# An audio tower's residual kept in the token bank: eight groups of four sequences on one core

## The chip, the core and the metric

The kernel runs on one core of a Trainium2 chip. The core has a matrix engine (PE in the profile, with its weight loads in a row of their own, PEld), VectorE (DVE), ScalarE (ACT), GpSimd (POOL) and SyncE (SP, which here only starts transfers). The metric is the time in microseconds of one execution on the device, as a median of several runs.

## The reference

The input is 32 sequences of 750 frames with 8 channels. The reference computes:

```python
h   = patches(x) @ tok_W + tok_b                 # 32 x 92 tokens of 128 features
x1  = layernorm(h)
xn  = x1 / rms(x1) * ln_g
act = silu(xn @ uv_w.T + uv_b)                   # u (256), v (256), base (128)
q, k = rope(base * gamma + beta)
kern = square(relu((q @ k.T + w_bias) / sqrt(128)))
h   = h + x1 + (u * (kern @ v)) @ o_w.T + o_b    # this sum is h2 in the kernel
y   = layernorm(h)
y8, w8 = fp8(y / max|y|), fp8(weight / max|weight|)
out = h + (y8 @ w8) * scales
```

The maximum of |y| runs over all tokens, so the last product can't start before every group has its second layernorm.

## The kernel before

**Tiling.** A group is four sequences, 368 tokens; there are 8 groups, 0 to 7. Tokens stand on partitions in three tiles of 128 (the third overlaps the second), so a group's tokens fill 384 columns of one PSUM bank. There are eight banks.

**Steps.** Every engine runs its own program, written out by hand, in steps k = 0 to 7; instructions on one engine run in the order written, and semaphores (`wait`) tie the engines together. Step k mixes work of several groups. On PE it holds, in this order: `base_product(k+1)` (three matmuls), `scores(k)`, `tokens(k+3)` (the token embedding, six matmuls and a bias row), the v projection of group k+1 in two halves, the transposes of the normalised tokens of group k+2 (`xn`, line 516), the weighted sum `kern @ v` of group k in two halves (line 537; its halves are two banks, `kv_ps[0]` and `kv_ps[1]`), the u projection of group k+1, the output bias (line 561) and the output product of group k (line 566), and the transposes of the second layernorm of group k-1 (line 400). In step 0 the tokens of group 3 come ahead of `base_product(1)`, and `scores(0)` behind it.

**Around PE.** ScalarE evaluates the projections (`silu`), writes the normalised tokens `xn`, squares the scores and rounds the transposed tokens to a high part (`xnTh`). VectorE then takes the low part (`low_bits`, line 1105), without which the next step's base product can't start. VectorE also rotates (`rotate`, line 970, and `rotate_rest`, line 978), gates the weighted sum with u (`gate`, line 962), adds the attention's output to the residual (`join`, line 987, which writes `h2`) and keeps the statistics of both layernorms. GpSimd multiplies by cosines and sines (`pcos`, `psin`) and takes the powers.

**Residual.** h + x1 is one scale and offset of the tokens. ScalarE (`kept_residual`, line 666), or VectorE for groups 1 and 2 (`early_residual`, line 1076), writes it to `h2` in SBUF. The output product goes to a bank of its own, `so_ps`, which also holds the scores; so the scores of group k wait until the join of group k-1 has read that bank.

**Prologue.** Before step 0 the centred weights `wuvh` and `wuvl` are built in three parts (`low_weights`, line 911); the third part is read from bank 7. The largest entry of the last weight is found there too (`weight_maximum`, a matmul that spreads it, `weight_largest`).

**End.** The last group is joined by tile (`join_tile`, line 1036). Then come the last powers and the maxima (`largest`, line 1028), the global maximum, and the quantised product with its stores.

Of the kernel before, what the change touches and what calls it, by code (L numbers as in the profile page):

```python
# [23 lines left out]
ACT = mybir.ActivationFunctionType  # L24
# [5 lines left out]
D = 128  # L30
# [4 lines left out]
T = GB * S  # L35
# [20 lines left out]
def build(nc, patches, tok_w, uv_t, o_t, ffn_w, cols, rows, bias_t, consts, out):  # L56
    ctx = ExitStack()
    with ctx:
# [19 lines left out]
        biasT = sb("biasT", [S, S])  # L78

# [62 lines left out]
        h_ps, tr_ps, ring, kv_ps, so_ps = (bank[0], bank[4]), bank[1], bank[2:4], bank[5:7], bank[7]  # L142
        ffn_ps = (*ring, *kv_ps, *h_ps, tr_ps, so_ps)

        def sems(*names):
# [5 lines left out]
        row_in, col_in, con_in, bias_in = sems(  # L151
            "row_in", "col_in", "con_in", "bias_in")
# [6 lines left out]
        wmax_part, wmax_all, wexp_ready, wq_ready = sems("wmax_part", "wmax_all", "wexp_ready", "wq_ready")  # L159
# [17 lines left out]
        o_tile_ready, tile_joined, yn_part_ready = sems("o_tile_ready", "tile_joined", "yn_part_ready")  # L177
# [46 lines left out]
        FIRST, LOOP_TO = -3, 5  # L224

# [7 lines left out]
        def centred_ps(i):  # L233

            return (ring[1], kv_ps[0], so_ps)[i][:, 0:UV_PART[i][1] - UV_PART[i][0]]
# [5 lines left out]
        def tokens_bank(g):  # L241

            return kv_ps[1] if g.n == 2 else h_ps[g.par] if g.n < 2 else h_ps[(g.n + 1) % 2]

        def scores_bank(g):


            return h_ps[g.n % 2] if g.late() else so_ps

        def swapped_bank(g):  # L250

            return kv_ps[0] if g.first() else scores_bank(g)

        def out_bank(j):

            return (so_ps, h_ps[0], h_ps[1])[j]

        def yT_bank(g):

            return so_ps if g.last() else tr_ps  # L260
# [24 lines left out]
        def _(sp):  # L285
# [9 lines left out]
            sp.dma_start(wffn[:, :], ffn_w).then_inc(ffnw_in, 16)  # L295
            load_x(Group(0, 3))
            sp.dma_start(biasT[:, :], bias_t).then_inc(bias_in, 16)
            sp.dma_start(wo[:, :, :], o_t.rearrange("(c p) d -> p c d", p=128)).then_inc(wo_in, 16)

# [29 lines left out]
        def _(pe):  # L329
# [39 lines left out]
            def scores(g):  # L369
                if g.there():  # L370

                    if g.late():
                        pe.wait_ge(res_ready, min(g.n + 2, G))
                    else:
                        wait(pe, h2_ready, g.n)
# [6 lines left out]
            def transpose_output(g):  # L382

                if g.there():
# [6 lines left out]
                    if (g + 3).there():  # L391
                        wait(pe, low_ready, g.n + 4)
                    else:
                        wait(pe, low_ready, G)
                        if g.last():
                            pe.wait_ge(h2_ready, G)
                        else:
                            wait(pe, yT_ready, g.n)
# [4 lines left out]
            def residual(n):  # L403

                mm(ffn_ps[n][:, 0:NT * D], ident, h2[:, n * NT * D:(n + 1) * NT * D], start=True, stop=False)

            def output_by_tile(g):
# [7 lines left out]
                pe.wait_ge(h2_ready, g.n)  # L415
                pe.wait_ge(kern_ready, G)
                pe.wait_ge(res_ready, G)
                for j in range(NT):
                    mm(out_bank(j)[:, 0:D], ones2[:, :], row2[:, R_OB:R_OB + D], start=True, stop=False)
                pe.wait_ge(prod_ready, 2 * g.n + 1)  # L420
                part(0, 0)
                part(1, 0)
                pe.wait_ge(prod_ready, 2 * g.n + 2)
                part(0, 1).then_inc(o_tile_ready, 1)
                part(1, 1).then_inc(o_tile_ready, 1)
                part(2, 0)
                part(2, 1).then_inc(o_tile_ready, 1)

            def base_product(g):
                if g.there():  # L430
                    if g.first():
                        pe.wait_ge(rawl_ready, 1)
                    else:
                        pe.wait_ge(wuvl_ready, 3)
# [878 lines left out]
```

## Time and profile before

| | before |
|---|---|
| median of 3 runs | 101.25 us (101.24 to 101.42) |
| the profiled execution's own time | 101.74 us |
| its span in the trace | 99.9 us |
| PE busy | 89.1 us, 89% of the span |
| PEld busy | 80.2 us, 80% |
| DVE busy | 82.6 us, 83% |
| ACT busy | 63.6 us, 64% |
| POOL busy | 52.5 us, 53% |

The span runs from the first to the last recorded instruction; the execution's own time has some 1.8 us around it. Busy shares are averages over a prologue, eight steps and an end, whose limits differ. PE's matmuls overlap, so the time that one takes from its engine is the distance to the next one's start and not its own length.

### The profile page before, as it was taken

The page shows a single profiled execution, that of the slowest core. Times are in us where ns is not written, and L with a number is a line of the kernel's source. Part 1 is how long each engine was busy: PE and PEld are TensorE (multiplying, and loading weights), DVE is VectorE, ACT ScalarE, POOL GpSimd, SP SyncE. Part 2 cuts the span into 40 slices and gives each one's busy share as a digit, 9 for nine tenths or more (in the row PEclk, how much of TensorE's full clock was granted, in tenths as well). Part 3 has the DMA queues.
Part 4 walks back from the last instruction along what each step waited for, and adds up shares of the span by engine and source line. Part 5 has one row for each costly group of instructions (what it writes and reads, how often), then busy time and mean ns, then how long its engine had stood idle before and what let it go on. Part 6 is the DMA issues. An engine that isn't in the chain of part 4 may idle for free. (4 is left out here: it accounts for less than half of the span.)

```text
span 99.9 us, 2060 instructions
## 1 busy us (share of the span) xinstructions
PE 89.1 (89%) x663; PEld 80.2 (80%) x663; DVE 82.6 (83%) x282; ACT 63.6 (64%) x148; POOL 52.5 (53%) x62
## 2 busy tenths in 40 slices
PE   5982999799899999999999999899899999949950
PEld 2571898689799999999999999799799985628830
DVE  5699989699986986999698699489999987799930
ACT  3725878584384788499399758966836115897630
POOL 1587593308069838938975993891729154000000
PEclk9999999999999999999999999999999999999999
DMA  2970000041041005004201100300000000002694
GB/s 56 331 231 2 0 0 3 0 99 58 0 97 54 3 12 144 2 0 87 70 3 37 42 0 0 75 7 0 0 0 0 0 7 3 0 0 57 180 261 105
DMA packets 6332, 5.06 MB, mean 51 GB/s; under 512 B 817, under 2 KB 6193, under 8 KB 6322
## 3 DMA queue, kind: packets, MB, share of 16 engines
q1 hardware_dynamic: 5904, 4.74, 17.6%
q10 hardware_dynamic: 418, 0.20, 0.8%
q8 instruction: 5, 0.08, 0.3%
q14 instruction: 5, 0.04, 0.1%
HBM read 2.30 MB, written 1.51 MB: 38 GB/s over the span
## 5 line engine op out<-in xcount | busy, mean ns | idle before, releaser
L537 PE MATMUL bank<-kern,vv 92*128 92x92 f32 x128 | 15.6, 275 | 0.9 <-ACT kern L656 0.9
L537 PEld LDWEIGHTS bank<-kern,vv 92*128 92x128 f32 x128 | 14.9, 192 | 1.5 <-issue 1.5
L809 POOL TENSOR_TENSOR pcos<-base,con 128x368 f32<-128x368 f32 x8 | 7.8, 972 | 14.3 <-ACT base L635 14.3
L837 POOL TENSOR_SCALAR yn<-h,mv,rr 128x128 f32<-128x128 f32 x18 | 14.1, 798 | 1.0 <-POOL rr L827 1.0
L962 DVE SCALAR_TENSOR_TENSOR prod<-bank,uT 128x368 f32<-128x368 f32 x16 | 8.5, 534 | 5.2 <-PE bank L537 5.2
L635 ACT ACTIVATE uT<-bank 128x368 f32<-128x368 f32 x14 | 6.4, 475 | 9.2 <-PE bank L341 9.1
L827 POOL TENSOR_TENSOR rr<-powin,expo 128x3 f32<-128x3 f32 x8 | 7.2, 899 | 7.9 <-DVE powin L1009 7.9
L854 POOL TENSOR_TENSOR rr<-powin,expo 128x6 f32<-128x6 f32 x7 | 9.4, 1337 | 2.2 <-DVE powin L1099 2.2
L566 PE MATMUL bank<-wo,prod 128*128 128x128 f32 x84 | 10.5, 274 | 0.0
L566 PEld LDWEIGHTS bank<-wo,prod 128*128 128x128 f32 x84 | 10.4, 191 | 0.0
L635 ACT ACTIVATE vv<-bank 92x512 f32<-92x512 f32 x16 | 9.1, 588 | 0.9 <-PE bank L341 0.7
L818 POOL TENSOR_TENSOR psin<-bswp,con 128x368 f32<-128x368 f32 x8 | 7.9, 988 | 2.4 <-DMA bswp<-base 2.4
L339 PE MATMUL bank<-xnTh,wuvh 128*128 128x368 f32 x21 | 8.1, 387 | 0.5 <-DVE wuvl L911 0.5
L596 PE MATMUL bank<-wout,yq 128*128 128x128 f32 x48 | 6.6, 283 | 1.7 <-DVE yq L1241 1.6
L596 PEld LDWEIGHTS bank<-wout,yq 128*128 128x128 f32 x48 | 5.7, 191 | 2.9 <-ACT wout L777 1.9
L453 PE MATMUL bank<-wtok,xT 128*128 128x128 f32 x48 | 7.7, 301 | 0.4 <-DMA xT<-patches 0.3
L339 PE MATMUL bank<-wuvh,xnTh 128*92 128x256 f32 x28 | 8.0, 286 | 0.0
L453 PEld LDWEIGHTS bank<-wtok,xT 128*128 128x128 f32 x48 | 6.7, 208 | 1.6 <-DMA wtok<-tok_w 1.0
L341 PE MATMUL bank<-wuvl,xnTh 128*92 128x256 f32 x28 | 7.8, 280 | 0.0
L340 PE MATMUL bank<-wuvh,xnTl 128*92 128x256 f32 x28 | 7.8, 280 | 0.0
L378 PEld LDWEIGHTS bank<-qT,kT 128*92 128x92 f32 x64 | 6.0, 161 | 1.8 <-DVE h L987 1.2
L378 PE MATMUL bank<-qT,kT 128*92 128x92 f32 x64 | 6.9, 250 | 0.6 <-DVE h L987 0.3
(156 smaller groups left out, 243.2 us busy)
## 6 DMA issues: line engine op xcount, KB each, us to landing
xT<-patches SPq DMA_DIRECT2D x8, 184.0 KB, 2.9
bswp<-base SPq DMA_DIRECT2D x12, 92.0 KB, 2.2
out<-h SPq DMA_DIRECT2D x7, 128.0 KB, 1.9
wuv<-uv_t SPq DMA_DIRECT2D x1, 320.0 KB, 3.2
out<-h SPq DMA_DIRECT2D x1, 224.0 KB, 2.6
out<-h SPq DMA_DIRECT2D x2, 112.0 KB, 2.6
con<-consts SPq DMA_DIRECT2D x1, 156.0 KB, 3.6
wo<-o_t SPq DMA_DIRECT2D x1, 128.0 KB, 3.1
```

The source lines that it names most:

```text
L339: mm(to, w[0], x[0], start=first, stop=False)
L340: mm(to, w[1], x[0], start=False, stop=False)
L378: last = mm(per_batch(scores_bank(g)[0:S, :], b), per_batch(kT[g.par], b), per_batch(qT[g.par], b), start=True, stop=True)
L453: mm(ps[:, j * D:(j + 1) * D], xT[g.n % 4][:, t0:t0 + 128], wtok[:, :], start=(j == 0), stop=False)
L537: last = mm(per_batch(kv_ps[c], b), vv[g.par][:, b, c * 128:(c + 1) * 128], per_batch(kern[g.par], b), start=True, stop=True)
L566: last = mm(so_ps[:, j * D:(j + 1) * D], prod[g.par][:, c, t0:t0 + 128], wo[:, c, :], start=False, stop=(j == NT - 1 and c == 1))
L596: return mm(bank_[:, lo:lo + D], yq[q][:, t0:t0 + 128], wout[:, :], start=False, stop=stop)
L635: run(to, src, ACT.Silu, **kw).then_inc(silu_done, 1)
L818: nc.gpsimd.tensor_tensor(by_seq(psin[g.par][:, :]), by_seq(bswp[g.par][:, :]), every_seq(con[:, K_SIN:K_SIN + S]), ALU.mult).then_inc(p_r ...
L837: last = nc.gpsimd.tensor_scalar(yn[g.par][:, j, :], h2[:, (g.n * NT + j) * D:(g.n * NT + j + 1) * D], mv2[g.par][:, j, 0:1], rr2[g.par][: ...
L854: nc.gpsimd.tensor_tensor(rr1[g.par][:, :], powin1[g.par][:, :], expo[:, :], ALU.pow).then_inc(pow1_ready, 1)
L962: v.scalar_tensor_tensor(prod[g.par][:, c, :], kv_ps[c][:, 0:T], 1.0 / D, uT[g.par][:, c, :], ALU.mult, ALU.mult).then_inc(prod_ready, 1)
```

## The change

Four banks (0, 4, 1 and 7) now hold tokens in turn. The residual is written back into the token bank that it was computed from, the output product is added on top of it there, and the join reads that bank and adds the output bias from a tile in SBUF (`obias`, loaded once). So the bias matmul of line 561 is gone for groups 0 to 6. Scores go to bank 5 (`kv_ps[0]`) and no longer wait for a join; the tokens of group g wait for the join of group g-4 instead. The transposed tokens go to bank 6 (`kv_ps[1]`), which the second half of the weighted sum also uses: the transposes move between the two halves of the v projection, ScalarE's rounding moves ahead of its two v evaluations, `low_bits` moves ahead of the gates, and the second half of the weighted sum waits for it.

```diff
-        h_ps, tr_ps, ring, kv_ps, so_ps = (bank[0], bank[4]), bank[1], bank[2:4], bank[5:7], bank[7]
+        tok_ps, ring, kv_ps = (bank[0], bank[4], bank[1], bank[7]), bank[2:4], bank[5:7]
...
             def tokens(g):
...
-                    if g.n in (3, 4):
-                        before = {3: 0, 4: 1}[g.n]
-                        pe.wait_ge(xn_ready, before + 1)
-                        pe.wait_ge(res_ready, before + 1)
+                    if g.n == 3:
+                        pe.wait_ge(wuvl_ready, 3)
                     else:
-                        wait(pe, res_ready, g.n - 1 if g.n > 4 else 0)
+                        wait(pe, h2_ready, g.n - 3)
...
                     for half in range(2):
+                        if half == 1:
+                            transpose_tokens(k + 2)
                         ps = ring_use(g, 1 + half)
...
                     for c in range(2):
-                        if g.first() and c == 1:
-                            pe.wait_ge(xn_ready, 3)
-                            pe.wait_ge(res_ready, 3)
+                        if c == 1:
+                            wait(pe, low_ready, min(g.n + 3, G))
+                            wait(pe, yT_ready, min(g.n - 1, G - 3))
                         for b in range(GB):
                             last = mm(per_batch(kv_ps[c], b), vv[g.par][:, b, c * 128:(c + 1) * 128],
                                       per_batch(kern[g.par], b), start=True, stop=True)
                         last.then_inc(kv_ready, 1)
+                        if g.last() and c == 0:
+                            output_bias()
...
+                if k.n == WEIGHT_STEP:
+                    pe.wait_ge(wmax_part, 1)
+                    pe.wait_ge(prod_ready, 2 * k.n + 1)
+                    spread(kv_ps[0], wmag).then_inc(wmax_all, 1)
...
-                    to = so_ps[:, 0:NT * D].rearrange("p (j d) -> p j d", j=NT)
-                    mm(to, ones2[:, :], row2[:, R_OB:R_OB + D].unsqueeze(1).to_broadcast([128, NT, D]),
-                       start=True, stop=False)
...
             def join(g):
...
-                    v.tensor_tensor(h2[:, bass.ts(g.n, NT * D)], so_ps[:, 0:NT * D], h2[:, bass.ts(g.n, NT * D)],
-                                    ALU.add).then_inc(h2_ready, 1)
+                    if g.n == 0:
+                        dve.wait_ge(obias_in, 16)
+                    v.tensor_tensor(h2[:, bass.ts(g.n, NT * D)].rearrange("p (j d) -> p j d", j=NT),
+                                    tokens_bank(g)[:, 0:NT * D].rearrange("p (j d) -> p j d", j=NT),
+                                    obias[:, :].unsqueeze(1).to_broadcast([128, NT, D]), ALU.add).then_inc(h2_ready, 1)
...
                 low_bits(g + 1)
+                rotate_rest(g)
                 low_weights(2)
-                rotate_rest(g)
-                weight_largest()
...
                 first_variances(k + 3)
+                low_bits(k + 2)
+                if k.n == WEIGHT_STEP:
+                    weight_maximum()
                 gate(k, 0)
...
                 gate(k, 1)
-                low_bits(k + 2)
+                if k.n == WEIGHT_STEP:
+                    weight_largest()
                 rotate_rest(k + 1)
...
-                largest(k + -2)
                 join(k + -1)
+                second_statistics(k + -1)
                 gate(k, 0)
-                second_statistics(k + -1)
-                gate(k, 1)
+                for j in range(NT):
+                    gate_last_tile(j)
...
                 second_variances(k)
+                largest(k + -2)
```

Bank 7 held the third part of the centred weights; it is now the bank of group 3's tokens. That is why the tokens of group 3 wait for `wuvl_ready` 3. On PE, the start of step 0 was, with bank numbers as the program has them:

```order
L453 MATMUL bank0<-wtok,xT3 128x128 [waits x_in3,res_ready,xn_ready]
L458 MATMUL bank0<-row2,ones2 128x384
L339 MATMUL bank3<-xnTh1,wuvh 128x368 [waits silu_done,low_ready,wuvl_ready]
...
L378 MATMUL bank7<-qT0,kT0 92x92 [waits rope_ready]
...
L537 MATMUL bank5<-kern0,vv0 128x92 [waits kern_ready,silu_done]
...
L537 MATMUL bank6<-kern0,vv0 128x92 [waits res_ready,xn_ready]
```

And on PE the same place reads now:

```order
L451 MATMUL bank7<-wtok,xT3 128x128 [waits x_in3,wuvl_ready]
L456 MATMUL bank7<-row2,ones2 128x384
L337 MATMUL bank3<-xnTh1,wuvh 128x368 [waits silu_done,low_ready,wuvl_ready]
...
L378 MATMUL bank5<-qT0,kT0 92x92 [waits rope_ready]
...
L464 MATMUL bank6<-con,xn0 128x128 [waits xn_ready]
...
L538 MATMUL bank5<-kern0,vv0 128x92 [waits kern_ready,silu_done]
...
L538 MATMUL bank6<-kern0,vv0 128x92 [waits low_ready]
```

So everything in step 0 now stands behind a token product that waits for the third part of the low weights, and the second half of the weighted sum stands behind the low bits of group 2 (`xnTl0`, made from bank 6).

On VectorE, the end of the prologue and step 0 were:

```order
L1105 SCALAR_TENSOR_TENSOR xnTl1<-bank1,xnTh1 128x368 [waits xnT_ready]
L911 TENSOR_TENSOR wuvl<-bank7,wuvh 128x256 [waits wuvh_ready]
L978 SCALAR_TENSOR_TENSOR qT0<-psin0,col,qT0 128x368 [waits half_ready,p_ready]
L978 SCALAR_TENSOR_TENSOR kT0<-psin0,col,kT0 128x368 [waits half_ready]
...
L1054 TENSOR_TENSOR ssum<-bank7,biasT 92x368 [waits qk_ready,bias_in,setup]
...
L1099 TENSOR_SCALAR powin11<-mv11 128x3
L962 SCALAR_TENSOR_TENSOR prod0<-bank5,uT0 128x368 [waits kv_ready,silu_done]
...
L962 SCALAR_TENSOR_TENSOR prod0<-bank6,uT0 128x368 [waits kv_ready,silu_done]
L1105 SCALAR_TENSOR_TENSOR xnTl0<-bank1,xnTh0 128x368 [waits xnT_ready]
```

On VectorE the same place reads now:

```order
L1131 SCALAR_TENSOR_TENSOR xnTl1<-bank6,xnTh1 128x368 [waits xnT_ready]
L1001 SCALAR_TENSOR_TENSOR qT0<-psin0,col,qT0 128x368 [waits half_ready,p_ready]
L1001 SCALAR_TENSOR_TENSOR kT0<-psin0,col,kT0 128x368 [waits half_ready]
L925 TENSOR_TENSOR wuvl<-bank7,wuvh 128x256 [waits wuvh_ready]
L1080 TENSOR_TENSOR ssum<-bank5,biasT 92x368 [waits qk_ready,bias_in]
...
L1125 TENSOR_SCALAR powin11<-mv11 128x3
L1131 SCALAR_TENSOR_TENSOR xnTl0<-bank6,xnTh0 128x368 [waits xnT_ready]
L977 SCALAR_TENSOR_TENSOR prod0<-bank5,uT0 128x368 [waits kv_ready,silu_done]
```

The third part of the low weights moved behind the rest of the rotations, and the low bits of group 2 moved from behind both gates to the place behind the variances.

## Rows read from the trace of the kernel before

**Rows 1.** The page: busy time of each engine, share of the span, instructions.
```profile
PE 89.1 (89%) x663; PEld 80.2 (80%) x663; DVE 82.6 (83%) x282; ACT 63.6 (64%) x148; POOL 52.5 (53%) x62
```

**Rows 2.** Timeline of PE: base products of groups 2, 3, 4, 6, 7 (start, us, instruction).
```profile
25.94 0.41 PE L339 MATMUL bank<-xnTh,wuvh 128*128 128x368 f32 x1
...
34.92 0.41 PE L339 MATMUL bank<-xnTh,wuvh 128*128 128x368 f32 x1
...
43.45 0.41 PE L339 MATMUL bank<-xnTh,wuvh 128*128 128x368 f32 x1
...
60.52 0.41 PE L339 MATMUL bank<-xnTh,wuvh 128*128 128x368 f32 x1
...
68.59 0.42 PE L339 MATMUL bank<-xnTh,wuvh 128*128 128x368 f32 x1
```

**Rows 3.** Timeline of step 3, PE and DVE; brackets: idle before, and its releaser.
```profile
44.09 0.73 PEld L378 LDWEIGHTS bank<-qT,kT 128*92 128x92 f32 x8 [0.19 <-DVE h L987]
44.81 0.86 PE L453 MATMUL bank<-wtok,xT 128*128 128x128 f32 x6
...
47.40 0.20 DVE L1098 TENSOR_SCALAR powin<-mv 128x3 f32<-128x3 f32 x1
47.44 1.92 PE L537 MATMUL bank<-kern,vv 92*128 92x92 f32 x16
47.52 0.15 DVE L1099 TENSOR_SCALAR powin<-mv 128x3 f32<-128x3 f32 x1
...
48.58 0.54 DVE L962 SCALAR_TENSOR_TENSOR prod<-bank,uT 128x368 f32<-128x368 f32 x1 [0.90 <-PE bank L537]
...
49.99 0.53 DVE L1105 SCALAR_TENSOR_TENSOR xnTl<-bank,xnTh 128x368 fp32r<-128x368 f32 x1
...
50.23 0.33 PE L561 MATMUL bank<-row,ones 128*128 128x384 f32 x1
50.40 1.50 PE L566 MATMUL bank<-wo,prod 128*128 128x128 f32 x12
```

**Rows 4.** Timeline of step 5, whose scores wait for no join.
```profile
61.11 0.81 PE L378 MATMUL bank<-qT,kT 128*92 128x92 f32 x8
...
61.71 0.33 PE L339 MATMUL bank<-wuvh,xnTh 128*92 128x256 f32 x1
...
62.03 0.54 DVE L1054 TENSOR_TENSOR ssum<-bank,biasT 92x368 f32<-92x368 f32 x1 [0.20 <-PE bank L378]
```

**Rows 5.** Timeline of the prologue's end: low weights, rest of the rotations, base product 1.
```profile
17.36 0.41 DVE L911 TENSOR_TENSOR wuvl<-bank,wuvh 128x256 fp32r<-128x256 f32 x1
17.69 0.58 DVE L978 SCALAR_TENSOR_TENSOR qT<-psin,col,qT 128x368 f32<-128x368 f32 x1
...
17.82 0.44 PE L339 MATMUL bank<-xnTh,wuvh 128*128 128x368 f32 x1 [0.48 <-DVE wuvl L911]
...
18.20 0.59 DVE L978 SCALAR_TENSOR_TENSOR kT<-psin,col,kT 128x368 f32<-128x368 f32 x1
```

**Rows 6.** Timeline of step 0, PE, DVE and POOL.
```profile
19.87 0.54 DVE L1054 TENSOR_TENSOR ssum<-bank,biasT 92x368 f32<-92x368 f32 x1 [0.88 <-PE bank L378]
...
21.64 1.99 PE L537 MATMUL bank<-kern,vv 92*128 92x92 f32 x16 [0.15 <-ACT kern L656]
...
22.57 0.96 POOL L818 TENSOR_TENSOR psin<-bswp,con 128x368 f32<-128x368 f32 x1 [2.40 <-DMA bswp<-base]
22.72 0.83 DVE L1098 TENSOR_SCALAR powin<-mv 128x3 f32<-128x3 f32 x1
23.42 0.41 PE L339 MATMUL bank<-xnTh,wuvh 128*128 128x368 f32 x1
```

**Rows 7.** Timeline of the end: the first join by tile, the last power, a maximum.
```profile
80.92 0.52 DVE L1036 TENSOR_TENSOR h<-bank,h 128x128 f32<-128x128 f32 x2 [0.23 <-PE bank L412]
...
83.18 0.87 POOL L827 TENSOR_TENSOR rr<-powin,expo 128x3 f32<-128x3 f32 x1 [0.57 <-DVE powin L1009]
83.22 0.55 DVE L1028 TENSOR_REDUCE amax<-yn 128x1 f32<-128x384 f32 x1
```

More of the change, by code:

```diff
@@ L413, in part @@
                               start=False, stop=(c == 1))
-                pe.wait_ge(h2_ready, g.n)
-                pe.wait_ge(kern_ready, G)
-                pe.wait_ge(res_ready, G)
+                pe.wait_ge(prod_ready, 2 * g.n + 1)
                 for j in range(NT):
[L419 to L427, printed above, removed]
+                    part(j, 0)
+                for j in range(NT):
+                    pe.wait_ge(gate_tile, j + 1)
+                    part(j, 1).then_inc(o_tile_ready, 1)
             def base_product(g):
@@ L459, in tokens, with transpose_tokens @@
                        start=False, stop=True).then_inc(h_ready, 1)
+            def transpose_tokens(g):
+                if g.there():
+                    wait(pe, xn_ready, g.n + 1)
+                    wait(pe, yT_ready, g.n - 3)
+                    for j, t0 in enumerate(TILE):
+                        last = nc.tensor.transpose(kv_ps[1][:, t0:t0 + 128], xn[g.par][:, j, :], ident)
+                    last.then_inc(xt_ready, 1)
             def step(k):
@@ L464, in step @@
                     base_product(g)
+                if g.last():
+                    scores(k)
                 if g.first() or g.last():
@@ L553, in step @@
                         pe.wait_ge(wo_in, 16)
-                    wait(pe, kern_ready, g.n + 1)
-                    if g.late():
-                        pe.wait_ge(h2_ready, g.n)
                 if g.last():
@@ L674, in transposed_output, with high_part @@
                     run(yT[:, bass.ts(g.n, T)], yT_bank(g)[:, 0:T], ACT.Copy).then_inc(yT_ready, 1)
+            def high_part(g):
+                wait(act, xt_ready, g.n + 1)
+                run(xnTh[g.par][:, :], kv_ps[1][:, 0:T], ACT.Identity, bias=0.0 if g.first() else 1.0).then_inc(xnT_ready, 1)
             def magnitudes(g):
@@ L707, in step @@
                     scores_squared(k)
+                g = k + 2
+                if g.there() and not g.first():
+                    high_part(g)
                 g = k + 1
@@ L716, in step @@
                 g = k + 2
-                if g.there():
-                    if g.first():
-                        high_weights(0)
-                    wait(act, xt_ready, g.n + 1)
-                    run(xnTh[g.par][:, :], tr_ps[:, 0:T], ACT.Identity,
-                        bias=0.0 if g.first() else 1.0).then_inc(xnT_ready, 1)
+                if g.first():
+                    high_weights(0)
+                    high_part(g)
                 if k.n == -2:
```

136 lines of the change are left out of this document (75 added, 61 removed).

## The prediction

> **What bounds the kernel now.** I read the page first: PE is busy for 89% of the span and no other engine comes near it [rows 1]. Then I read PE's timeline from step to step. The base product that opens each step starts every 8.53 us from step 2 to step 4 (34.92 to 60.52 in three steps), after 8.98 us for step 1 and before 8.07 us for step 5 [rows 2]. Inside a steady step PE is idle in one place only: its weight load for the scores waits 0.19 us for the join on VectorE [rows 3]. So a steady step is as long as PE's list of matmuls and that wait, and it falls by what leaves this list. VectorE has slack in it: it waits 0.90 us for the first half of the weighted sum ahead of the first gate [rows 3]. In step 0 it is otherwise: PE waits for others there, for the low weights at 17.82 and for the squared scores at 21.64 [rows 5, 6], and what comes later there moves every step behind it. I therefore price the prologue, the steps and the end apart.
>
> **The steady steps.** The output bias takes the 0.17 us from 50.23 to 50.40 on PE [rows 3]; it goes, and the join that takes it over keeps its form, one operand in PSUM and one in SBUF. The scores no longer wait for the join: from the base product to the first matmul behind the scores it is now 1.36 us (43.45 to 44.81) with the wait and 1.19 us (60.52 to 61.71) in step 5, where no join is waited for [rows 2 to 4], so another 0.17 goes. The join is now waited for by the tokens, 1.19 us into the step. In step 3 the scores, right behind the join, started at 44.09, 0.64 into it [rows 2, 3], so a join as late as 0.5 us later would still be hidden. That leaves 8.53 - 0.34 = 8.19 us.
>
> Against this stands the new wait of the second half of the weighted sum for the low bits. Queued behind it on PE are the u projections, the output product and the next base product. The first half starts 3.99 us into the step (43.45 to 47.44), 3.82 without the 0.17, and half a weighted sum is 0.89 us (half of 21.64 to 23.42) [rows 2, 3, 6]; so PE asks at 4.71. VectorE ends its variances 4.22 us into the step (47.52 and 0.15) and the low bits take 0.53 [rows 3]: 4.75, and 4.80 with the 0.05 that a semaphore took from the end of the low weights (17.36 and 0.41) to PE's start at 17.82 [rows 5]. If VectorE comes earlier by the 0.17 that the scores gain, it is 4.63. The wait lies between 0 and 0.09; I take 0.03, since most of VectorE's work there follows the scores. The low bits themselves fill VectorE's 0.90 us of waiting, and cost 0.53 if that cover is gone. Steps last 8.22 us.
>
> **Step by step.** Step 1: 8.98 to 8.22, -0.76. Step 2: -0.31, but it takes over the spread of the weight's maximum. That is two matmuls of 128 columns on PE, and twelve of that size fill at most 1.50 us [rows 3], so 0.25 at most, and VectorE's two reductions of 128 columns, of which the first lies in the 0.90 us of waiting. I take +0.25, so -0.06. Steps 3 and 4: -0.31 each. Step 5 had no join to wait for, so only the bias goes, -0.17; step 6 is bound by the chain through the scores and the squares as before, and loses the bias too, -0.17. Together -1.78 us.
>
> **Step 0, where the loss is.** Bank 7 is read by the third part of the low weights, and VectorE now does that part behind the rest of the rotations. These two start 0.51 us apart (17.69, 18.20), so they now start at 17.36 and 17.87, the low weights at 18.38; they end at 18.79, and PE gets them at 18.84 [rows 5]. PE then has the tokens of group 3, 0.86 us [rows 3], where before they were done in the shadow of the wait. The base product of group 1 starts at 19.70 in place of 17.82, the scores 0.59 later (60.52 to 61.11) at 20.29, and VectorE adds their bias 0.92 later (61.11 to 62.03) at 21.21 in place of 19.87 [rows 2, 4, 6]. From there to the first variance VectorE's list is the same and took 2.85 us (19.87 to 22.72) [rows 6]: 24.06. It includes the residual of group 2, now written to PSUM and not to SBUF, which no row shows; I keep its price, with a fifth of a microsecond either way. The variances take 0.12 and 0.15 (47.40, 47.52), the low bits 0.53 [rows 3]: 24.86, 24.91 on PE. PE's first half of the weighted sum can start 1.77 us behind the biased scores (19.87 to 21.64) [rows 6], at 22.98, and is through at 23.87. So PE stands still for another 1.04 us. Behind it come the second half, 0.89, and what took 2.52 us before (23.42 to 25.94) less the bias, 2.35 [rows 2, 6]: base product 2 starts at 28.15 and not at 25.94, **+2.2 us**. The gates, the swapped half of group 1 (its transfer starts 1.88 us later with the base product) and the join lie inside these waits. Bounds: if the low bits were on time, +1.2; if the step went worse as in the collision below, +3.0.
>
> **The end.** By tile, the last gate lets PE's last products start sooner, but the output bias now stands between the two halves of the last weighted sum and pushes the second one back, and the three first halves of the output go ahead of the first second half. The first join by tile waited 0.23 us for PE [rows 7]; that wait bounds the gain, the three first halves (0.22 each by the twelve in 1.50 us [rows 3]) bound the loss at about the same. I take 0. The maximum moved behind the variances adds 0.55 us to VectorE's list right ahead of the next maximum; there the last power on GpSimd ends at 84.05 (83.18 and 0.87) while that maximum ended at 83.77 [rows 7], so 0.28 of it is covered and at most 0.27 remains. VectorE's own idle time ahead of 83.22 covers a part of that; I take +0.1, between 0 and 0.27. The new transfer of the bias tile and the later one of the weight are needed long after they land.
>
> **Sum.** +2.2 - 1.78 + 0.1 = +0.5 us. The trace's own execution took 101.74 us around a span of 99.9, half a microsecond over the median of 101.25; on its own time this is 102.25, on the median **101.75 us**. About 0.2% (0.2 us) is what a measurement of this kernel can tell from no change.
>
> **Rivals.**
> *The low bits of group 2 come in time in step 0.* Then PE's 1.04 us of waiting go and the steps win: 101.75 - 1.04 = 100.7, faster. For it speaks that VectorE's 2.85 us from the scores on contain work for later steps only. Against it speaks the order of its list, which puts all of it ahead of the low bits. It decides the sign once the wait is below 0.3 us. Chance 0.2.
>
> *A collision in step 0.* VectorE's first variance took 0.83 us at 22.72, where it takes 0.20 in step 3; it had started 0.15 us into GpSimd's `psin` (22.57 to 23.53) and ended with it [rows 3, 6]. The page "SBUF — State Buffer" of the Trainium skill, section "Who interferes with whom", says that VectorE in its two-port modes and GpSimd exclude each other from a shared port pair for a whole instruction, whoever issues first; by that rule the time would be this rival's if the two meet, and that row agrees. In the new order the variances run from 24.06 to 24.33, and `psin` of group 1, 1.88 us later with its transfer, starts at 24.45. A transfer faster by 0.2 us makes them meet, and the low bits then come behind `psin`, which ends at 25.2: some 0.8 us more, 102.55. Chance 0.15.
>
> *The steps don't shrink.* VectorE and GpSimd have a round of their own through the powers, `yn`, `psin`, the rotations, the maximum and the join, and if that round, and not PE, holds 8.53 us, steps 1 to 4 keep 0.31 us each and more: 103.0. Against it speaks VectorE's wait of 0.90 us inside it [rows 3]; that it is on another branch speaks for it. Chance 0.08.
>
> *Gain and loss cancel*, with the end by tile worth its 0.23 and step 0 cheaper by as much: 101.25 within 0.2. Chance 0.15.
>
> **How the numbers follow.** The forecast holds 0.42 of the chance, with a range of its own of 101.3 to 102.2 from the bounds of the residual in PSUM, the end, and 0.06 us per step; about 0.04 of it lies within 0.2% of before and 0.03 below. Slower by over 0.2%: 0.35 of the forecast, the collision and the unshrunk steps, 0.58. Same: 0.15 and 0.04, 0.19. Faster: 0.2 and 0.03, 0.23. The range from 100.7 to 102.6 leaves out the long steps and half of the first rival.
>
> **What would show it.** In the new trace: no line of output bias in steps 0 to 5 and base products 8.2 us apart from step 1 on; PE idle until 18.8 us ahead of the tokens of group 3, released by the low weights; PE idle for about 1 us between the halves of the first weighted sum, released by the low bits; base product 2 near 28.15 us, base product 7 near 69.2; the first join by tile 0.3 to 0.5 us later than 80.92. I am wrong if base product 2 starts before 27.4, if the steps are not near 8.2, or if the end by tile gives or takes more than 0.3 us.

## The result and the profile after

| | median, us | runs, us | ratio to before (95% interval) |
|---|---|---|---|
| before | 101.33 | 101.24 to 101.42 | 1 |
| changed kernel | 103.57 | 102.90 to 103.88 | 1.0213 (1.0161 to 1.0264) |

The change made the kernel 2.2 us slower, where 0.5 us was forecast. The profiled execution of the changed kernel is the fastest of its four, 102.90 us around a span of 101.1. The mean granted clock of TensorE was 0.980 to 0.983 in these four runs; in the profiled run of before it was 1.00. (The table of before now has a fourth run.) Below, a time of a run and its mean clock are read together; the medians hold all runs, while the ratios leave out those that were set apart as disturbed (two of ten in experiment 1, one in 3, four in 4, one of five in 12).

The page of the changed kernel, its busy line and the row of the granted clock in tenths over 40 slices of the span:

```profile
PE 90.6 (90%) x656; PEld 82.3 (81%) x656; DVE 82.5 (82%) x284; ACT 63.4 (63%) x148; POOL 53.2 (53%) x62
...
PEclk9999999958999999999999999999999999999999
```

PE has seven instructions fewer than in [rows 1], and is busy for longer. The second line shows why: two slices, some 20 to 25 us into the span, are not at full clock. The windows of 2 us show them better (columns: stretch and its length, busy time and instructions of PE, weight loads, VectorE, ScalarE and GpSimd, then PE's granted clock):

```profile
16.00:18.00 2.00, 0.77 (x5) 0.46 (x3) 2.00 (x7) 1.34 (x3) 0.00 (x0) 1.00 0.00 0
18.00:20.00 2.00, 1.11 (x8) 1.11 (x9) 0.83 (x2) 0.00 (x0) 0.00 (x0) 1.00 0.00 0
20.00:22.00 2.00, 2.00 (x13) 1.96 (x13) 0.01 (x1) 1.31 (x4) 0.75 (x1) 0.54 0.04 8
22.00:24.00 2.00, 2.00 (x13) 2.00 (x12) 2.00 (x7) 1.44 (x4) 0.21 (x1) 0.60 0.54 120
24.00:26.00 2.00, 1.33 (x12) 1.17 (x10) 1.97 (x9) 1.24 (x3) 1.82 (x2) 1.00 0.18 68
```

For some 3 us the array ran at the lower of its two levels, 1.2 in place of 2.4 GHz. Ahead of it PE had been idle for 2.1 of the four us from 16 to 20. PE's timeline through that place (start, duration, instruction, count; in brackets the idle time before it and what ended it):

```profile
18.89 0.94 PE L451 MATMUL bank<-wtok,xT 128*128 128x128 f32 x6 [2.12 <-DVE wuvl L925]
...
19.84 0.33 PE L337 MATMUL bank<-xnTh,wuvh 128*128 128x368 f32 x1
...
20.45 1.43 PE L378 MATMUL bank<-qT,kT 128*92 128x92 f32 x8
...
26.01 1.13 PE L538 MATMUL bank<-kern,vv 92*128 92x92 f32 x8 [0.68 <-DVE xnTl L1131]
...
29.27 0.41 PE L337 MATMUL bank<-xnTh,wuvh 128*128 128x368 f32 x1
```

The tokens of group 3 wait 2.12 us for the third part of the low weights and start at 18.89, base product 1 at 19.84. Up to there the forecast holds within 0.14 us (18.84 and 19.70). Then the eight matmuls of the scores take 1.43 us; at full clock they take 0.81 [rows 4]. VectorE and GpSimd behind them:

```profile
21.99 0.54 DVE L1080 TENSOR_TENSOR ssum<-bank,biasT 92x368 f32<-92x368 f32 x1 [3.16 <-PE bank L378]
...
24.00 0.59 DVE L993 SCALAR_TENSOR_TENSOR qT<-pcos,col,tq 128x368 f32<-128x368 f32 x1
...
24.85 0.60 DVE L1124 TENSOR_SCALAR powin<-mv 128x3 f32<-128x3 f32 x1
25.36 0.15 DVE L1125 TENSOR_SCALAR powin<-mv 128x3 f32<-128x3 f32 x1
25.43 0.53 DVE L1131 SCALAR_TENSOR_TENSOR xnTl<-bank,xnTh 128x368 fp32r<-128x368 f32 x1
```

```profile
24.00 1.41 POOL L832 TENSOR_TENSOR psin<-bswp,con 128x368 f32<-128x368 f32 x1 [1.79 <-DMA bswp<-base]
```

The biased scores come at 21.99 (forecast 21.21), so 0.78 us are lost by then. VectorE's list from there to the first variance takes 2.86 us, as forecast (2.85), so all of it reaches the variances. The first of them starts inside `psin` and ends with it: 0.60 us in place of 0.20 [rows 3], and from its start to that of the low bits it is 0.58 us in place of 0.27. The low bits start at 25.43 (forecast 24.33), PE waits 0.68 us for them, and base product 2 starts at 29.27: 3.33 us later than in [rows 2], where 2.2 were forecast. Of the 1.12 us beyond the forecast 0.78 came ahead of the biased scores, 0.31 at the variances and 0.03 elsewhere.

From there on the steps go as forecast. Base products 3 to 7 of the changed kernel:

```profile
37.52 0.41 PE L337 MATMUL bank<-xnTh,wuvh 128*128 128x368 f32 x1
...
45.99 0.41 PE L337 MATMUL bank<-xnTh,wuvh 128*128 128x368 f32 x1
...
54.23 0.41 PE L337 MATMUL bank<-xnTh,wuvh 128*128 128x368 f32 x1
...
62.47 0.41 PE L337 MATMUL bank<-xnTh,wuvh 128*128 128x368 f32 x1
...
70.37 0.42 PE L337 MATMUL bank<-xnTh,wuvh 128*128 128x368 f32 x1
```

These are steps of 8.25, 8.47, 8.24, 8.24 and 7.90 us; 8.22, 8.47, 8.22, 8.22 and 7.90 were forecast. The end on VectorE:

```profile
82.74 0.52 DVE L1062 TENSOR_TENSOR h<-bank,h 128x128 f32<-128x128 f32 x2 [0.20 <-PE bank L419]
...
84.64 1.00 DVE L1054 TENSOR_REDUCE amax<-yn 128x1 f32<-128x384 f32 x2
...
85.76 0.15 DVE L1040 SCALAR_TENSOR_TENSOR nmr<-mv,rr 128x3 f32<-128x3 f32 x1
```

The last weighted sum of the changed kernel on PE, then that of the kernel before with its last `nmr` (the offset of the last layernorm) on VectorE:

```profile
79.16 1.03 PE L538 MATMUL bank<-kern,vv 92*128 92x92 f32 x8
```

```profile
77.40 1.92 PE L537 MATMUL bank<-kern,vv 92*128 92x92 f32 x16
...
84.09 0.16 DVE L1014 SCALAR_TENSOR_TENSOR nmr<-mv,rr 128x3 f32<-128x3 f32 x1
```

The first join by tile waits 0.20 us for PE (0.23 in [rows 7]), and the two maxima stand behind the variances. Base product 7 was 1.78 us later than before (70.37 and 68.59 in [rows 2]), the last weighted sum is 1.76 later, the first join by tile 1.82, and the last offset 1.67. So from base product 7 to the last offset the changed kernel is 0.11 us shorter.

### The profile page after: what moved, and what is told of

Its sections match the earlier page's. It is cut to its first block and busy times, and to the rows that moved or that the text cites. A ratio compares the mean times of both kernels' runs of the same rounds, so it can differ in the third digit from the quotient of the medians.

```text
span 101.1 us, 2073 instructions
## 1 busy us (share of the span) xinstructions
PE 90.6 (90%) x656; PEld 82.3 (81%) x656; DVE 82.5 (82%) x284; ACT 63.4 (63%) x148; POOL 53.2 (53%) x62
## 5 line engine op out<-in xcount | busy, mean ns | idle before, releaser
L451 PE MATMUL bank<-wtok,xT 128*128 128x128 f32 x48 | 9.2, 341 | 2.4 <-DVE wuvl L925 2.1
L451 PEld LDWEIGHTS bank<-wtok,xT 128*128 128x128 f32 x48 | 8.0, 243 | 4.0 <-DVE wuvl L925 2.4
L977 DVE SCALAR_TENSOR_TENSOR prod<-bank,uT 128x368 f32<-128x368 f32 x15 | 8.0, 536 | 2.4 <-PE bank L538 2.0
L832 POOL TENSOR_TENSOR psin<-bswp,con 128x368 f32<-128x368 f32 x8 | 8.7, 1086 | 2.0 <-DMA bswp<-base 1.8
L337 PE MATMUL bank<-wuvh,xnTh 128*92 128x256 f32 x28 | 8.8, 314 | 0.0
L641 ACT ACTIVATE vv<-bank 92x512 f32<-92x512 f32 x16 | 8.6, 587 | 0.0
L339 PE MATMUL bank<-xnTl,wuvh 128*128 128x368 f32 x21 | 7.1, 339 | 0.0
```

Source lines behind the costliest of these rows:

```text
L337: mm(to, w[0], x[0], start=first, stop=False)
L339: return mm(to, w[0], x[1], start=False, stop=last)
L451: mm(ps[:, j * D:(j + 1) * D], xT[g.n % 4][:, t0:t0 + 128], wtok[:, :], start=(j == 0), stop=False)
L641: run(to, src, ACT.Silu, **kw).then_inc(silu_done, 1)
L832: nc.gpsimd.tensor_tensor(by_seq(psin[g.par][:, :]), by_seq(bswp[g.par][:, :]), every_seq(con[:, K_SIN:K_SIN + S]), ALU.mult).then_inc(p_r ...
L977: v.scalar_tensor_tensor(prod[g.par][:, c, :], kv_ps[c][:, 0:T], 1.0 / D, uT[g.par][:, c, :], ALU.mult, ALU.mult).then_inc(prod_ready, 1)
```

## The experiments

Three theories were set against each other. By theory A the forecast's idle time of TensorE ahead of the tokens of group 3 had a second price, the granted clock, on top of the order. By theory B only the order of the queues counts, and it was mispriced. Theory C puts the loss in the residual in PSUM or the end.

**1. The low weights ahead of the rotations again.**

```diff
-                rotate_rest(g)
                 low_weights(2)
+                rotate_rest(g)
```

> The changed kernel with the third part of the low weights back ahead of the rest of the rotations. TensorE then waits some 1.1 us and not 2.1 us ahead of the tokens of group 3. Theory A (after the 2.1 us of idleness TensorE's granted clock falls to half, and that is most of what step 0 cost beyond the forecast): the clock stays at 1.00 in every stretch, the scores of group 0 last 0.8 us and not 1.4, their biased scores come near 20.3 us in place of 21.99, and the median is 101.3 to 101.9 us, with runs within 0.3 us of one another. Theory B (the clock does not matter, only the order does): 1.0 us comes back and no more, 102.6 us. Theory C (the loss is in the residual written in PSUM or in the end of the program): no change, 103.3 to 103.8 us.

Median 101.10 us (100.91 to 103.57, 10 runs), ratio 0.9969 (0.9943 to 0.9995), a little under theory A's 101.3. PE waited 1.07 us and the clock was 1.00 in the profiled run; base product 2 came at 27.21. Eight runs lie between 100.91 and 101.57 at clocks of 0.995 to 1.00, the other two, against theory A's expectation, at 103.24 and 103.57 with 0.981 and 0.983. So the residual in the bank and the end aren't what costs (theory C falls). The two runs at the lower clock have no profile; whether the clock alone makes up their 2 us is not shown.

**2. The changed kernel's own order, with PE kept busy while it waits.**

```diff
                     if g.n == 3:
+                        pe.wait_ge(swp_silu, 1)
+                        pe.wait_ge(wuvl_ready, 2)
+                        keep_clock(kv_ps[0], 8)
                         pe.wait_ge(wuvl_ready, 3)
```

> The changed kernel in its own order, with eight matmuls of zeros of 512 columns (about 0.22 us each) on TensorE ahead of its wait for the third part of the low weights; their result is read by nobody. Nothing comes earlier by the order. Theory A: the clock stays at 1.00, the biased scores of group 0 come near 21.2 us in place of 21.99, the low bits of group 2 come 0.4 to 1.1 us earlier (the less, the more the first variance still meets GpSimd's psin), the median falls by 0.4 to 1.1 us to 102.5 to 103.1, and the runs lie closer together. Theory B: no change, 103.3 to 103.8 us.

Median 103.25 us, ratio 1.0153 (1.0073 to 1.0234). Neither expectation was met as written: two of the four runs took 102.55 and 102.66 us at clocks of 0.999 and 1.00, the other two 103.83 and 104.02 at 0.979 and 0.978. The profile is one of the latter, and shows where the clock went:

```profile
16.57 1.90 PE L351 MATMUL bank<-zeros 128*128 128x512 bf16 x8
18.82 0.94 PE L454 MATMUL bank<-wtok,xT 128*128 128x128 f32 x6 [0.35 <-DVE wuvl L928]
...
20.27 0.81 PE L378 MATMUL bank<-qT,kT 128*92 128x92 f32 x8
...
25.32 1.43 PE L541 MATMUL bank<-kern,vv 92*128 92x92 f32 x8 [1.15 <-DVE xnTl L1134]
```

The scores are back at 0.81 us, and the biased scores come at 21.19 (forecast 21.21). The half clock now follows the next idle stretch, the 1.15 us that PE waits for the low bits, a wait that the forecast had at 1.04. The windows of that run:

```profile
20.00:22.00 2.00, 1.80 (x17) 1.55 (x15) 0.81 (x3) 1.53 (x5) 0.97 (x1) 1.00 0.04 8
...
26.00:28.00 2.00, 2.00 (x10) 2.00 (x9) 1.37 (x4) 0.23 (x1) 0.23 (x1) 0.50 0.00 0
28.00:30.00 2.00, 2.00 (x13) 2.00 (x12) 0.42 (x1) 0.72 (x2) 0.00 (x0) 0.65 0.00 0
```

**3. The tokens of group 3 behind the scores of group 0.** The third part of the low weights is then no longer waited for by anything early.

```diff
-                if k.n != -1:
-                    tokens(k + 3)
                 if k.n == 0:
                     base_product(k + 1)
-                if k.n == 0:
                     scores(k)
+                if k.n != -1:
+                    tokens(k + 3)
```

> The changed kernel with the tokens of group 3 behind base product 1 and the scores of group 0 on TensorE; VectorE's list is not changed. Base product 1 then waits for the low bits of group 1 only (about 17.45 us) and the scores for the rest of the rotations (about 18.5). Theories A and B: biased scores near 19.4 us in place of 21.99, base product 2 near 26.3 in place of 29.27, and the median 100.4 to 101.0 us; the idle time of TensorE falls into two pieces of about 0.6 us, so by theory A the clock stays at 1.00. Theory C: no change, 103.3 to 103.8 us.

Median 100.82 us (100.36 to 103.06, 10 runs), ratio 0.9946 (0.9913 to 0.9978), within the expectation; the biased scores came at 19.42, base product 2 at 27.10, 0.8 later than expected. Of this 0.27 is a wait of VectorE for the tokens, and some 0.45 the first variance, which met `psin` here too:

```profile
22.64 0.62 DVE L1123 TENSOR_SCALAR powin<-mv 128x3 f32<-128x3 f32 x1
```

```profile
22.28 0.96 POOL L831 TENSOR_TENSOR psin<-bswp,con 128x368 f32<-128x368 f32 x1 [2.54 <-DMA bswp<-base]
```

PE waits 1.02 us for the low bits behind it. One of the ten runs had a clock of 0.978, and is the one of 103.06 us.

**4. The residual of group 2 behind the low bits.**

```diff
-                if k.n == 0:
-                    early_residual(k + 2)
                 rotate(k + 1, 0)
...
                 low_bits(k + 2)
+                if k.n == 0:
+                    early_residual(k + 2)
```

> The changed kernel with the residual of group 2 (three operations, 1.04 us) moved on VectorE from ahead of the variances of step 0 to behind the low bits of group 2. If the second half of the first weighted sum is held by VectorE's list, as the prediction has it, the low bits come up to 1.0 us earlier, TensorE's wait of 0.68 us ahead of that half goes, and the median falls by 0.5 to 0.9 us to 102.7 to 103.1. The clock still falls ahead of it by theory A, so the spread of a microsecond stays. If GpSimd's psin (24.00 to 25.41) holds the variances wherever they stand, the gain is under 0.3 us: 103.3 or more.

Median 102.44 us (101.03 to 102.97, 10 runs), ratio 1.0042 (0.9995 to 1.0089): the wait ahead of the second half is gone (the two halves run as one group of sixteen at 24.67), a little more than the expected gain. By the medians it is 1.1% slower than before (101.32). PE's wait for the low weights was left at 2.11 us, and eight of ten runs had a clock of 0.982 or 0.983 (101.23 us, and 102.28 to 102.97); the two at full clock took 101.03 and 101.65. In the profiled run the granted clock was 0.55 from 19 to 20 us already, so here the six token matmuls are the first to be slow, 1.52 us in place of 0.94:

```profile
18.94 1.52 PE L451 MATMUL bank<-wtok,xT 128*128 128x128 f32 x6 [2.11 <-DVE wuvl L925]
```

**5. PE kept busy at both places.** Beside the eight matmuls of experiment 2, four more between the halves of the first weighted sum:

```diff
                         last.then_inc(kv_ready, 1)
+                        if g.first() and c == 0:
+                            keep_clock(ring_use(g + 1, 3), 4)
```

> The changed kernel in its own order, with the eight matmuls of zeros ahead of the wait for the low weights and four more (about 1 us) between the two halves of the first weighted sum, the place where the clock fell in the profile with eight. By theory A idleness at these two places is what brings the clock down, so no run falls below 0.99, all lie within 0.4 us of one another, and the median is that of the two undisturbed runs with eight: 102.4 to 102.7 us; the changed kernel without its clock loss. If the clock falls for another reason than idleness, runs at 0.98 near 103.9 us remain.

Median 102.44 us (102.26 to 102.99, 6 runs), ratio 1.0089 (1.0055 to 1.0123). All six runs have clocks of 0.996 to 1.00; the spread is 0.7 us and not 0.4, from the one at 102.99. PE's two waits are now 0.36 and 0.30 us:

```profile
18.99 0.94 PE L454 MATMUL bank<-wtok,xT 128*128 128x128 f32 x6 [0.36 <-DVE wuvl L930]
...
24.18 1.03 PE L351 MATMUL bank<-zeros 128*128 128x512 bf16 x4
25.51 1.13 PE L541 MATMUL bank<-kern,vv 92*128 92x92 f32 x8 [0.30 <-DVE xnTl L1136]
```

Matmuls that compute nothing made the changed kernel 1.1 us faster (103.57 to 102.44; 1.2% by the ratios), with no instruction of VectorE in another place. That is the part of the clock, and theory B falls for it: no order of the queues changed here. The two profiled runs show less of it. Base product 2 starts 0.50 us earlier (28.77 in place of 29.27), and the spans are alike, 101.2 and 101.1 us, since the end behind VectorE's last instruction is longer in experiment 5 (from 97.50, and from 98.00 in the changed kernel). But one is the slowest of its six runs and the other the fastest of its four.

**6. The collision taken away.** On top of experiment 5, in step 0 only:

```diff
+                if k.n == 0:
+                    first_means(k + 3)
+                    first_variances(k + 3)
                 rotate(k + 1, 0)
-                first_means(k + 3)
-                first_variances(k + 3)
+                if k.n != 0:
+                    first_means(k + 3)
+                    first_variances(k + 3)
                 low_bits(k + 2)
```

> The kernel with the twelve matmuls of zeros, and in step 0 the means and variances of group 3 ahead of the first rotation on VectorE instead of behind it, so that they come at about 23.5 us, ahead of GpSimd's psin (23.77). The work in front of the low bits is the same, only the order differs. If the meeting with psin is what the step cost beyond its forecast at full clock (0.6 to 0.7 us in the variances in place of 0.2), the first variance takes 0.2 us, the low bits start near 24.3 in place of 24.74, and the median is 0.4 to 0.6 us lower, 101.9 to 102.2 us. If the variances would wait for something else there, it stays at 102.4 to 102.7.

Median 101.95 us (101.72 to 102.21, 10 runs), ratio 1.0047 (1.0025 to 1.0069): another 0.49 us, as expected. VectorE, GpSimd and PE of this kernel:

```profile
23.55 0.17 DVE L1129 TENSOR_SCALAR powin<-mv 128x3 f32<-128x3 f32 x1
23.63 0.16 DVE L1130 TENSOR_SCALAR powin<-mv 128x3 f32<-128x3 f32 x1
...
24.21 0.53 DVE L1136 SCALAR_TENSOR_TENSOR xnTl<-bank,xnTh 128x368 fp32r<-128x368 f32 x1
```

```profile
23.80 1.32 POOL L837 TENSOR_TENSOR psin<-bswp,con 128x368 f32<-128x368 f32 x1 [1.78 <-DMA bswp<-base]
```

```profile
28.07 0.42 PE L337 MATMUL bank<-xnTh,wuvh 128*128 128x368 f32 x1
```

The same two instructions, ahead of `psin`, take 0.17 and 0.16 us. Base product 2 starts at 28.07; the forecast was 28.15.

**7. Both moves, 3 and 4.**

> The changed kernel with both moves: the tokens of group 3 behind the scores of group 0 on TensorE, and the residual of group 2 behind the low bits on VectorE. The wait of 1.02 us ahead of the second half of the first weighted sum goes, since the low bits then end near 22.4 us, before the first half is through; base product 2 starts near 26.1 us in place of 27.10. The median falls from 100.8 to 99.7 to 100.2 us, under both kernels. If the rest of step 0 takes the place of that wait, it stays above 100.5.

Median 99.81 us (99.76 to 99.87, 4 runs), ratio 0.9822 (0.9785 to 0.9858), with base product 2 at 26.14. PE's idle stretches in the prologue's end are then 0.79 and 0.23 us. This is the version that beats both kernels.

**8. The kernel before, with its low weights behind the rotations.**

```diff
-                low_weights(2)
                 rotate_rest(g)
+                low_weights(2)
                 weight_largest()
```

> The kernel before, with its third part of the low weights moved behind the rest of the rotations, as in the changed one, and nothing else. TensorE then stands idle for some 1.5 us in place of 0.48 ahead of base product 1, and the scores of group 0 come 0.6 us later. The order alone gives 101.8 to 102.1 us. By theory A the clock now falls to half behind that idle time in at least some runs (mean clock 0.98 to 0.985), and these take 0.6 us or more beyond the others; if the changed kernel's clock fell for another reason, all runs keep 0.99 to 1.00.

Median 101.99 us (101.76 to 102.27, 10 runs), ratio 1.0033 (1.0006 to 1.0060). The order costs what was expected, and the clock did not fall in any of ten runs (0.992 to 1.00), though PE stood idle for 1.49 us. The second half of the expectation failed; by its words that speaks for another cause than idle time, and experiment 12 tries a longer stretch.

**9 and 10. The end undone, and the two moves again beside it.** In number 9, on the kernel of number 7:

```diff
-                    pe.wait_ge(gate_tile, j + 1)
+                    if j == 0:
+                        pe.wait_ge(prod_ready, 2 * g.n + 2)
...
-                for j in range(NT):
-                    gate_last_tile(j)
+                gate(k, 1)
...
                 quantise_weight()
+                largest(k + -2)
                 join(k + -1)
...
                 second_variances(k)
-                largest(k + -2)
```

> The kernel with the two moves (99.8 us), and in its last steps the second half gated whole instead of by tile, and the maximum of group 5 back ahead of the seventh join. By the forecast's step on the end (gating by tile worth 0, the moved maximum costs up to 0.1) it stays at 99.7 to 99.9 us. If the end by tile is worth the 0.23 us of the old wait, it rises by 0.2 or more, to 100.0 us; if the moved maximum cost something, it falls by 0.1 to 0.3.

> The kernel with the two moves once more, as the reference of this set: 99.7 to 99.95 us again, no run above 100.2, with TensorE's longest idle time in the prologue's end and step 0 at 0.8 us.

Number 10 took 99.89 us (99.83 to 100.05, 5 runs), ratio 0.9852 (0.9838 to 0.9866), as expected. Number 9 took 100.08 us (99.81 to 100.90, 5 runs), ratio 0.9894 (0.9855 to 0.9934); its three runs at clocks of 0.994 to 1.00 are 99.81, 100.03 and 100.08, the two at 0.982 and 0.983 took 100.69 and 100.90. By the medians the difference is not settled, and the two profiled runs are alike in their whole time (100.03 and 100.05 us). Up to the last offset the traces say more. The last offset on VectorE, first in number 9 and then in number 10:

```profile
82.88 0.16 DVE L1040 SCALAR_TENSOR_TENSOR nmr<-mv,rr 128x3 f32<-128x3 f32 x1
```

```profile
82.64 0.15 DVE L1039 SCALAR_TENSOR_TENSOR nmr<-mv,rr 128x3 f32<-128x3 f32 x1
```

Their last weighted sums had started at 75.92 in number 9 and at 76.04 in number 10:

```profile
75.92 1.03 PE L538 MATMUL bank<-kern,vv 92*128 92x92 f32 x8
```

```profile
76.04 1.03 PE L537 MATMUL bank<-kern,vv 92*128 92x92 f32 x8
```

So it is 6.96 us from there to the offset against 6.60, and the gating by tile and the moved maximum together gain 0.36 us on this stretch of the profiled runs, where the forecast had them at a loss of 0.1.

**11. The place of the output bias filled again.** On the kernel of number 7:

```diff
                     ps = tokens_bank(g)
+                    mm(ps[:, 0:NT * D], zeros[:, 0:128], zeros[:, 0:NT * D], start=False, stop=False,
+                       skip_group_check=True)
                     for c in range(2):
```

> The kernel with the two moves, and ahead of each output product of groups 0 to 6 one matmul of zeros of 384 columns that adds nothing, about 0.16 us, where the output bias was added before. The forecast has a steady step as long as TensorE's list: then seven of them cost 0.9 to 1.2 us, 100.7 to 101.0. If the steps are held by the round over VectorE and GpSimd, or have slack, they cost under 0.5 us, up to 100.3.

Median 100.98 us (100.72 to 101.10, 5 runs), ratio 0.9955 (0.9939 to 0.9971): 1.09 us over number 10. Base products 2 and 7, first of this kernel and then of number 10:

```profile
26.05 0.41 PE L337 MATMUL bank<-xnTh,wuvh 128*128 128x368 f32 x1
...
68.04 0.41 PE L337 MATMUL bank<-xnTh,wuvh 128*128 128x368 f32 x1
```

```profile
26.12 0.41 PE L337 MATMUL bank<-xnTh,wuvh 128*128 128x368 f32 x1
...
67.24 0.41 PE L337 MATMUL bank<-xnTh,wuvh 128*128 128x368 f32 x1
```

Five steps take 41.99 us against 41.12, 0.17 more for each matmul that was put back. The steady steps are as long as PE's list.

**12. The idle time made in the kernel before.** On the kernel of number 8:

```diff
-                if k.n != -1:
-                    tokens(k + 3)
                 if k.n == 0:
                     base_product(k + 1)
+                if k.n != -1:
+                    tokens(k + 3)
```

> The kernel before with its third part of the low weights behind the rest of the rotations (alone 101.99 us, 1.49 us of idle time, clock 1.00) and its tokens of group 3 behind base product 1, so that TensorE stands idle for 2.3 to 2.5 us in one piece; nothing of the residual, the join or the end is changed. By the order alone 102.5 to 102.8 us. By theory A the clock falls to half behind that idle time in most runs (mean clock 0.98 to 0.985) and those take 0.6 to 1.3 us more, 103.1 to 104.0; if the fall belongs to something else in the changed kernel, all runs keep 0.99 to 1.00 and lie within 0.5 us of one another.

Median 102.78 us (102.67 to 104.89, 5 runs), ratio 1.0162 (1.0113 to 1.0212). Three runs lie at 102.67 to 102.78 with clocks of 0.995 to 1.00, two at 103.92 and 104.89 with 0.979 and 0.975: the loss of the clock follows the idle time into the old kernel, but in two of five runs and not in most. The profile is of a run at 0.998, although PE was idle for 2.34 us:

```profile
19.00 0.43 PE L339 MATMUL bank<-xnTh,wuvh 128*128 128x368 f32 x1 [2.34 <-DVE wuvl L911]
```

## Why the prediction was wrong, step by step

**What bounds it, and the steady steps: right.** Each of the five steps came within 0.03 us of its forecast, and experiment 11 shows the reason given for it. In the trace no wait of PE or of its weight loads is left from 45 to 58 us, where before the loads for the scores waited 0.20. Only the remark that no other engine comes near PE reads [rows 1] too lightly: VectorE is at 83%, PE at 89%.

**The start of step 0: right.** Low weights, tokens and base product 1 came within 0.14 us of the times in the forecast.

**The price of step 0, +2.2 us: the failed step.** It was worked out with PE's matmuls at their durations in the rows of before, that is at a full clock; the idle stretches that it forecast itself (the tokens waiting until 18.84, and another 1.04 us ahead of the second half) were priced as lost time alone. The trace has +3.33. Two things are in the difference, and with both taken away, in experiment 6, base product 2 starts at 28.07 and the kernel is 0.47% slower than before, where 28.15 and 0.5% (0.5 us of 101.25) were forecast.

*The clock* is the larger by the medians: 1.1 us between the changed kernel and experiment 5. In the profiled run of the changed kernel it is the 0.78 us at the biased scores; between the profiled runs of the two it is 0.50 us at base product 2. Which of these holds for the average run stays open, as three of the four runs of the changed kernel have no profile. That idle time brings it on is shown by experiments 2 and 5, which only fill it: with the first stretch filled the half clock comes behind the second one or not at all, with both filled it does not come. How often it comes, by runs with a mean clock under 0.985: all 4 of the changed kernel and 8 of 10 in experiment 4, with 2.1 us of idle time; 2 of 5 in experiment 12 with 2.3 us; none of 10 in experiment 8 with 1.49 us; 2 of 4 in experiment 2, with 0.35 and 1.15 us; 2 of 10 in experiment 1 and 1 of 10 in experiment 3, with two waits of 0.6 to 1.1 us each; 4 of the 55 runs of before that were taken beside the experiments; none of 16 with both places filled (5 and 6); 2 of 19 with 0.8 us at most and no wait for the low bits (7, 9, 10 and 11), both in experiment 9. The page "TensorE: Matmul & The Clock Gate" of the Trainium skill, section "Part 1: The HAM clock gate", says that the chip watches activity in a window that runs free of the kernel's start, so that the point at which the clock turns differs from run to run. The traces agree: behind the same idle stretch the clock fell 1.3 us after PE had resumed in the changed kernel, and within 0.2 us in experiment 4.

*The collision* was a rival with a chance of 0.15 and 0.8 us. It came true in place, and costs 0.49 us (experiments 5 and 6; 0.4% by their ratios); in the changed kernel's trace it is the 0.31 us at the variances. The forecast kept the two 0.12 us apart (variances until 24.33, `psin` from 24.45) by carrying the landing time of the transfer over from before; in the changed kernel it lands in 2.1 us in place of 2.6 (medians of its two halves from issue to landing), and so it does in experiment 5 with the clock at 1.00; that was more than the margin. The line of before, then that of the changed kernel:

```profile
DMA to landing us min/median/max: 2.5/2.6/2.8
```

```profile
DMA to landing us min/median/max: 2.1/2.1/2.2
```

The landing time goes with the time of the issue. In all fourteen traces it is 2.1 us where the first half is issued at 20.3 us or later (seven kernels, with 8 and 12, which are the kernel before in another order), and 2.6 to 3.0 us where it is issued at 20.1 us or earlier (the other seven); the reason was not tried. The later start that the forecast gave the transfer (1.88 us behind 19.1) already puts it among the short ones. With the scores as late as the half clock made them, the variance at 24.85 would have met `psin` at the old landing time too (an estimate: 24.00 and 0.5, so from 24.5 on).

The page "SBUF — State Buffer" of the Trainium skill, section "Who interferes with whom", says that, of an instruction of VectorE and one of GpSimd that both need the shared port pair, the second stands still until the first is through; the variance of 0.60 us that ends with `psin` agrees, and so does 0.17 us ahead of it.

**Step 6, -0.17, and the end, +0.1: both missed, and the misses cancel.** From base product 7 to the last weighted sum 0.02 us were won and not 0.17. From there to the last offset it is 6.60 us in place of 6.69: 0.09 won, where 0.1 was to be lost. Together that is 0.11 won where 0.07 was forecast, near by luck. Experiment 9 against 10 has the gating by tile and the moved maximum as a gain of 0.36 us in the traces, beyond the 0.3 that the prediction named as its limit; with both undone the stretch is 6.96 us, 0.27 longer than in the kernel before, where the output bias stood in another place. Which of the three parts gives what was not tried. The 0.22 us of a first half of the output is 0.25 by the rows named for it (two of twelve in 1.50); the forecast took 0 and did not use it.

**The range** left out the measured time since its upper end was the collision alone; no case of it joined two losses, or had the clock.

What stays open: what decides in a single run whether the clock falls. A longer stretch alone does not order the runs: experiment 12 with 2.34 us lost it in 2 of 5, the changed kernel with 2.12 in 4 of 4. And two of the five runs of experiment 9 had a clock of 0.982 to 0.983, with a prologue that lost none in experiments 7, 10 and 11; no profile of them exists.

## What to carry to other kernels

When a reordering makes TensorE stand idle where it was not, price it twice: as time, and as a stretch at half clock behind it that comes in some runs; the row of the granted clock and the mean clock of each run tell them apart, and a few matmuls of zeros in the gap show what the clock alone costs. When a forecast keeps two instructions of VectorE and GpSimd apart by a tenth of a microsecond, count their meeting as likely. And look first for what made the new wait necessary: here the token product could stand behind the scores and the residual behind the low bits, and the same change then gave 1.5% (experiment 10) in place of costing 2%.

## What the runs showed of the hardware that was not expected

- TensorE's granted clock fell to half about 1.3 us after PE had resumed work from an idle stretch of 2.12 us, and was back some 3 us later; in experiment 4 it fell within 0.2 us of the resumption. One kernel, unchanged, shows both cases: 102.55 and 104.02 us in experiment 2.
- The hold between VectorE and GpSimd works the other way too: `psin` took 0.96 us in experiment 5, and 1.41 and 1.32 us in the changed kernel and experiment 6, where a rotation of VectorE with two operands in SBUF ran at its start (24.00 to 24.59, 23.70 to 24.29).
- Writing a residual into PSUM costs no more than into SBUF: the three operations of group 2 took 1.04 us in the changed kernel, and 1.03 us in experiment 8, where they write SBUF.
